# Order of key copies, scores, state additions and weight sums in a gated linear attention layer with a ternary feed-forward

## What was changed

TensorE: scores and the turning of the keys go in front of the outputs of the unit before. ScalarE: the copy of the turned keys goes in front of the gate's exponential and logarithm. VectorE: in units with queries the clips go between the state additions and the key decay goes ahead of the last addition; in the others the first clip goes ahead of the first addition and the second between the two. Of the 64 weight sums VectorE has 47 instead of 29, and ScalarE 17 instead of 35; 13 of the 18 that move are in the first nine units.

```diff
-        MEAN_V = list(range(MV)) + [mean_pieces(u)[-1] for u in range(-2, NU) if len(mean_pieces(u)) > 1]
+        def mean_on_v(u):
+
+            p = mean_pieces(u)
+            return p[3 - 2 - u % 2:] if len(p) == 3 else p[1:] if len(p) == 2 else p if u % 4 == 1 else []
+
+        MEAN_V = list(range(MV)) + [i for u in range(NU) for i in mean_on_v(u)]
         MEAN_A = [i for i in range(64) if i not in MEAN_V]
@@ TensorE
                 if u + 2 < NU:
                     gate(u + 2)
+                if has_q(u):
+                    scores(u)
+                turn_keys(u)
                 if u and has_q(u - 1):
                     outs(u - 1)
-                if u >= 0 and has_q(u):
-                    scores(u)
-                if u >= 0:
-                    turn_keys(u)
@@ ScalarE
                     pair_decay(u + 1)
+                key_turned(u)
                 if u + 2 < NU:
                     gate_log(u + 2)
-                if u >= 0:
-                    key_turned(u)
@@ VectorE
                 if u + 2 < NU:
                     scan(u + 2)
-                for i in jobs:
-                    clip(i)
-                for p in range(unit(u)[3] // 128):
-                    add_state(u, p)
-                if u + 1 < NU:
+                if has_q(u):
+                    for p in range(2):
+                        add_state(u, p)
+                        for i in jobs[p:p + 1]:
+                            clip(i)
+                    add_state(u, 2)
+                    if u + 1 < NU:
+                        key_decay(u + 1)
+                    add_state(u, 3)
+                else:
+                    for i in jobs[0:1]:
+                        clip(i)
+                    add_state(u, 0)
+                    for i in jobs[1:2]:
+                        clip(i)
+                    add_state(u, 1)
                     key_decay(u + 1)
```

## What the kernel has to compute

```python
def _L0_attn_ref(x, Wq, Wk, Wv, Wg, Wo):          # H, DK, DV = 8, 128, 128
    q = _l2norm((x @ Wq).reshape(Bb, Tt, H, DK))
    k = _l2norm((x @ Wk).reshape(Bb, Tt, H, DK))
    v = (x @ Wv).reshape(Bb, Tt, H, DV)
    alpha = jax.nn.sigmoid(x @ Wg).reshape(Bb, Tt, H, DK)
    def step(S, qkva):
        q_t, k_t, v_t, a_t = qkva
        S = a_t[..., None] * S + k_t[..., None] * v_t[:, :, None, :]
        o_t = jnp.einsum('bhkv,bhk->bhv', S, q_t)
        return (S, o_t)
    _, o = jax.lax.scan(step, S0, xs)
    return o @ Wo

def weight_quant(w):
    scale = 1.0 / jnp.clip(jnp.mean(jnp.abs(w)), 1e-05)
    return jnp.clip(jnp.round(w * scale), -1.0, 1.0) / scale
def bitlinear(x, w, b):
    return jnp.einsum('bsd,fd->bsf', act_quant(rmsnorm(x)), weight_quant(w)) + b

x = _layernorm(x + _L0_attn_ref(x, ...))           # x: 4 x 4096 x 1024
x = _layernorm(x + bitlinear(gelu(bitlinear(x, w1, b1)), w2, b2))   # w1: 4096 x 1024
```

## Where the time went without the edit

| what | value |
| --- | --- |
| measured, median of 3 | 952.7 us |
| the profiled execution's own time | 955.26 us |
| its span, slowest core | 953.7 us |
| PE / DVE / ACT / POOL busy | 826.5 / 691.6 / 506.0 / 182.1 us |
| key copies L733 | 40, first at 88.6, last at 393.6 us |
| PE, DVE, ACT busy in 103 to 173 us | 60.90, 56.32, 60.04 us |
| PE, DVE, ACT busy in 306 to 390 us | 65.86, 66.84, 74.07 us |
| PE busy in 460 to 954 us | 476.61 us |

### One profiled run, no edit

How to read it: one execution, slowest core, us unless ns; L and a number is a source line. 1 busy time by engine, 2 the same in 40 slices (tenths; PEclk the granted TensorE clock), 3 DMA queues, 4 the chain that set the end, 5 groups by cost and what they waited for, 6 DMA issues and landing times.

```text
span 953.7 us, 16690 instructions; the slowest of 8 cores (935.7 to 953.7 us)
## 1 busy us (share of the span) xinstructions
PE 826.5 (87%) x4692; PEld 393.6 (41%) x4692; DVE 691.6 (73%) x1319; ACT 506.0 (53%) x854; POOL 182.1 (19%) x228
## 2 busy tenths in 40 slices
PE   2999888878887777435799999999999999999995
PEld 1444444444444443212344444444444444444442
DVE  0025778778786787614889888888889888988882
ACT  1335888879887888412354343535353435444351
POOL 3000454343443443301000000000000000000000
PEclk9999999999998999767989999999999999999999
DMA  9996898897987876771334242334334342333132
GB/s 136 168 233 192 251 244 255 237 228 228 248 224 213 217 243 211 125 218 45 70 64 89 68 110 59 97 78 100 76 80 92 85 101 55 78 67 78 29 80 81
DMA packets 147625, 132.35 MB, mean 139 GB/s; under 512 B 121680, under 2 KB 121808, under 8 KB 146640
## 3 DMA queue, kind: packets, MB, share of 16 engines
q1 hardware_dynamic: 142032, 116.09, 46.4%
q0 software_dynamic: 5504, 15.21, 10.6%
HBM read 108.72 MB, written 12.58 MB: 127 GB/s over the span
## 4 chain that ended last, share of the span: by engine, by line
PE 63%; DMA 11%; DVE 10%; issue 9%; ACT 6%; DVEq 1%; POOL 0%; SPq 0%; ACTq 0%; POOLq 0%
PE ps L628 22%; PE pt L637 22%; DMA stg<-w1t 7%; PE ps L618 6%; PE ps L471 3%; PE pt L471 3%; DMA xT<-od 2%; PE ps L493 2%; DVE work L939 2%; PE ps L483 2%; PE ps L504 2%; DMA tern<-wv 2%; DVE tern L974 1%; DVE wmp L955 1%; ACT work L733 1%
## 5 line engine op out<-in xcount | busy, mean ns | idle before, releaser
L628 PE MATMUL ps<-tern,xT 128*128 128x512 fp8e4 x1024 | 231.4, 385 | 18.3 <-DMA xT<-xT 12.7
L628 PEld LDWEIGHTS ps<-tern,xT 128*128 128x128 bf16 x1024 | 101.3, 99 | 144.1 <-issue 27.4
L457 POOL TENSOR_TENSOR work<-work,stg 128x1024 f32<-128x1024 f32 x16 | 38.0, 2376 | 452.4 <-DVE work L1065 452.4
L637 PE MATMUL pt<-tern,vt 128*128 128x512 fp8e4 x512 | 111.8, 379 | 0.0
L1083 DVE SCALAR_TENSOR_TENSOR vt<-ps,scp,stg 128x512 f32<-128x512 f32 x128 | 89.7, 741 | 18.5 <-PE ps L628 17.9
L809 ACT ACTIVATE vt<-vt 128x1024 f32<-128x1024 f32 x64 | 66.0, 1053 | 32.5 <-DVE vt L1083 32.3
L887 DVE TENSOR_TENSOR_SCAN work<-below,work 128x520 f32<-128x520 f32 (+1 forms) x40 | 45.3, 1133 | 49.1 <-ACT work L691 42.5
L756 ACT ACTIVATE stg<-stg,scp 128x1024 int32<-128x1024 f32 x64 | 72.0, 1142 | 13.6 <-DMA stg<-w1t 13.0
L1089 DVE TENSOR_REDUCE sct<-vt 128x1 f32<-128x1024 f32 x64 | 77.4, 1212 | 1.2 <-ACT vt L809 1.2
L618 PE MATMUL ps<-xT 128*128 128x512 bf16 x256 | 59.5, 387 | 21.0 <-DMA xT<-od 19.4
L795 ACT ACTIVATE wts<-work 128x1024 f32<-128x1024 f32 x16 | 16.9, 1057 | 114.2 <-DVE work L1030 114.2
(11 more groups left out here) (127 smaller groups left out, 1306.1 us busy)
## 6 DMA issues: line engine op xcount, KB each, us to landing
stg<-w1t SPq DMA_DIRECT2D x64, 512.0 KB, 7.6
stg<-w2t SPq DMA_DIRECT2D x64, 512.0 KB, 5.5
wts<-xtm SPq DMA_DIRECT2D x16, 512.0 KB, 4.2
xT<-xdm POOLq DMA_DIRECT2D x4, 1024.0 KB, 34.4
od<-work SPq DMA_DIRECT2D x32, 128.0 KB, 5.3
out<-work SPq DMA_DIRECT2D x8, 512.0 KB, 2.9
out<-stg SPq DMA_DIRECT2D x8, 512.0 KB, 3.0
tern<-wv POOLq DMA_DIRECT2D x2, 1024.0 KB, 20.1
```

Of the source, the lines that this page charges most:

```text
L628: mm = pe.matmul(ps[s % 4][:, 0:512], N1T[t % 2][:, c * 128:(c + 1) * 128], tern[:, c * 4096 + s * 512:c * 4096 + (s + 1) * 512], start=(c ...
L637: mm = pe.matmul(ps_z[half], N2F[t % 2][bb][:, c2 % 8 * 128:(c2 % 8 + 1) * 128], tern[:, 32768 + c2 * 1024 + half * 512:32768 + c2 * 1024 ...
```

## A guess before measuring

The prediction took a loop of VectorE and ScalarE, waiting for each other once per attention unit, as the bound. Middle units +4 us and first nine +4 us made +8 at the outside, taken as +5: 957.5 us, range 944 to 967.

## Measured

Change in run time: +1.3%.

The ratio of the times, after to before, is 1.0128 (95% interval 1.0096 to 1.0160): about 12 us slower. Predicted were 957.5 us, range 944 to 967.

What follows compares the result with a forecast made beforehand.

Steps and rivals of the forecast that it cites:

- TensorE's 35 us wait for the key copy: Attention stage: TensorE waits 35 us for the key copy (L733), but the prediction does not read TensorE as the bound.
- that loop: Attention units: scan, clips, state additions, key decay, clamp on VectorE, then root, square, exponentials, gate functions on ScalarE; copy adds 0.5 us.
- What spaced state additions give back: VectorE: additions spaced by clips or key decay give back 0.5 us in the last 13 units, 0.2 to 0.3 in others.
- Net nothing in the last 13 units and 4 us in the 17 before: Key copy's cost less the spacing's gain: nothing in the last 13 units, +0.25 us in each of 17 before, 4 us.
- The first nine units, put at 4 us: VectorE gets 13 more sums, 15.7 us against 7.2 us waiting; three-sum units take about 8.5 against 7.6 us: 4 us more.
- The step from a sum of +8 us down to +5 us: Whole kernel: the terms sum to +8 us at the outside; the prediction takes +5.
- The other side, 938 us: Strongest rival: TensorE's key-copy wait is on the path in half the units, 15 us to gain; no chance of its own.

## Looking back

### Why the direction was right and the size too small

The main cause of the slowdown is two parts of the change in about equal measure: the key copy ahead of the gate functions on ScalarE, and the larger share of the weight sums on VectorE, with three of them in a row ahead of the mean limits. The forecast time was 957.5 us, and 964 to 966 us were measured. The kernel after took 1.0128 of the time before. With the key copy alone put back it took 1.0054, with the weight sums alone put back 1.0076, and with both put back 0.9952, faster than before. So the copy costs 0.0074 to 0.0124 (7 to 12 us of 952) and the sums 0.0052 to 0.0102 (5 to 10 us); they overlap by some 5 us, and the two reorderings that are left give 4.6 us.

- **TensorE's 35 us wait for the key copy is not the bound: right.** The copy moved ahead in the kernel before, and nothing else, brought that wait from 35 to 5 us and made the kernel 12 us slower (1.0128). The gaps came back in front of other matmuls, 21.4 us for GpSimd and 18.9 us for ScalarE's key squares. In the full change TensorE is not wholly off the path: VectorE's state additions waited 5.6 us for its products against 2.3 us before (mean of eight cores, 103 to 395 us), and what that costs was not isolated. The Trainium skill, page "Perfetto Trace Analysis", section "Identifying Performance Opportunities", says to find the most-contended engine first and then let what its gaps wait for come sooner, and warns that the busy share of the matmuls is no good measure of TensorE's headroom. The trace bears the warning out: by busy time TensorE leads from 103 to 173 us (60.9 of 70 us, ScalarE 60.0), and to close its largest gap made the kernel slower; from 306 to 390 us ScalarE leads, with 74 of 84 us.
- **VectorE and ScalarE wait for each other once per unit, and that loop sets the pace: right for the late units,** also in size. The forecast put the copy's 0.5 us into it. With the copy alone the lag grew by 0.42 us per unit over the last 20 units, and VectorE's wait for the gate logarithm rose from 35 to 58 us.
- **What spaced state additions give back, put at 0.5 us in units with two clips: right.** From the end of the scan to the clamp 3.45 us became 2.82 us. With the two engines' new orders alone these units are 0.43 us shorter.
- **Net nothing in the last 13 units and 4 us in the 17 before: right in the sum.** The lag behind the kernel before, at the scans, was 6.5 us at scan 11, 10.7 at scan 26 and 10.5 at scan 39. With the key copy put back it was 5.2, 6.0 and 1.1 us, so that some 3 of the 4.2 us between scans 11 and 26 are the copy's. The lag grew more in steps (1.3 us at scan 14, 1.2 us at scan 19) than in equal parts, and with the copy put back these two steps are there as well (1.3 and 0.7 us), so that they are not the copy's alone.
- **The first nine units, put at 4 us because VectorE would be full in the units with three sums: the step that failed.** At the scan of the eighth unit the lag was 1.3 us: the sums had mostly filled idle time of VectorE, whose waits for the gate logarithm from 103 to 173 us fell from 7.2 to 1.8 us. That the lag was 4.7 us one scan later, near the 4 us forecast, is luck, as it did not come that way: the loss came at one point. The limits of the first weight matrix are computed on VectorE behind the sums of the eighth unit, three instead of one (3.46 us against 1.21 us), and TensorE may turn the keys of the ninth unit only behind them. It waited 2.95 us instead of 0.62 us, and the eight matmuls behind took 3.62 us instead of 1.89 us, at a granted clock of 0.50 (1.2 GHz). Two units cost 5.2 us. With only the two extra sums of that unit given back to ScalarE these two units cost 2.1 us, and with all 18 given back 1.9 us. The time went from 1.0128 to 1.0091 of before, and as these intervals overlap, it is open how much of the sums' 5 to 10 us is this one unit's. The low clock is not the work of that wait alone: with it down to 0.70 us the eight matmuls still took 3.55 us, and only with sums and key copy both back did the clock stay at 1.00. The trace of before had the wait for the limits, with 0.6 us; the forecast left it out.
- **The step from a sum of +8 us down to +5 us: without ground.** The forecast gave no reason for it, and 12 us were measured. Nor did the waits for loads take anything off: from 147 to 150 us they fell from 285 to 42 GB/s, as the sums at the end of the unit free the ring's buffers late, and ScalarE's waits for pieces from 103 to 395 us, mean of eight cores, were 8.0 us against 6.1 us. How much of the lag comes from these waits was not isolated.
- **The other side, 938 us, if the copy's wait were on the path for half of the units:** refuted by the copy alone, which was slower.

### What to carry to other kernels

A wait of a busy engine is worth its length only if no loop runs past it. Where two other engines each wait for the other once per round, put their stages end to end, and put nothing into that chain that can run beside it: here it cost 0.4 to 0.5 us per late unit, 12 us in all when done alone, though it took 30 us of one wait off TensorE; most of them came back as other waits. When work moves to an engine with idle time, look for the single points where others wait for something behind it (limits, flags, the last reader of a buffer); here two sums of 1.2 us at one such point cost 3.1 us within two units, where the 18 moved sums together cost 3.3 us there. And a change of several parts should be measured part by part: two of these four made up a gain of 4.6 us while the whole lost 12 us.

### What the runs showed that was not expected

- The granted clock can fall behind short waits. With the unit's two extra sums given back, TensorE waited 1.86 and 0.70 us with short matmuls between, and eight matmuls soon behind took 3.55 us instead of 1.89 us at a clock of 0.50; with 2.95 us in place of the 0.70 us they took 3.62 us. So on this core the 1.7 us were lost with and without the long wait. On the six cores where the eight matmuls can be read as one row they took 2.62 to 3.62 us with it and 1.89 to 3.55 us without.
- A state addition that reads the result of the one ahead of it and stands right behind it follows after 0.45 us (four in 1.70 us, 0.35 us the last). With another instruction between two of them that instruction starts 0.27 us behind the addition (353.98 - 353.71).
- The costs don't add up. In the kernel before, the new sums alone cost 0.0090 of the time and the new copy alone 0.0128; the whole change cost 0.0128. In the last units the new sums alone have a steady lag (9.5 us at scan 26, 9.4 at scan 39), while the copy alone goes on losing (8.2 to 14.2 us).
